# Attention stage of a hybrid block: maxima ahead of the wait for weights, far norms on ScalarE, batch 1 projected between the first scores, weight searches spread

## The chip, the cores and the metric

The kernel runs on one core of one Trainium2 chip. The core has five engines with instruction queues of their own: TensorE (PE, matrix products into PSUM), VectorE (DVE), ScalarE (ACT), GpSimd (POOL) and SyncE (SP, which issues transfers). Semaphores order them. The metric is the time of one execution on the device in microseconds (us), lower is better.

## The reference

The input x has 4 batches of 512 tokens with 128 features. Four layers follow, each on a layer norm and with a residual:

```
x = x + attn_a(layernorm(x))   # 16 heads of 8, rotary q and k, causal softmax, Wo, bo
x = x + ffn(layernorm(x))      # sigmoid gate, top 2 of 8 experts, plus one shared expert, 512 wide
x = x + attn_b(layernorm(x))   # projection, 3-tap convolution, scan over 512 steps, gate
x = x + ffn(layernorm(x))
```

Only the first layer is touched, and in it the preparation of the expert weights, which runs behind it: each weight is scaled by a power of two that follows from the largest absolute weight, and split into a high and a low fp16 part.

## The kernel before

**Pairs.** The attention loop runs over 32 pairs of heads (`PAIRS`; n = 8 a + p is pair p of batch a). For each pair TensorE makes the scores twice: `scores(n, u)` with a query per partition, from which VectorE takes each query's maximum (`row_max`, L1827), and `scores_T(n, u)` with a key per partition (L1300), from which ScalarE takes exponentials (`exps`, L941). The maximum reaches the second form as two more rows of the query tile `q1T`: VectorE splits it into two bf16 words (`split_max`, L1836), TensorE turns them (`turn_max`, L1287), VectorE copies them out of PSUM (`copy_max`, L1842), and SyncE places them with two small transfers (`place_max`, L617). `scores(n + 2)` run two pairs ahead. `weigh_values` (L1325) multiplies exponentials and values, `weighed_T` and `divide` finish every second pair.

**Slots.** All these units pass through three PSUM slots in one fixed order (`ring_order`); a unit can be made when the unit three places earlier has been read.

**Batches.** For each batch a the norm's statistics (`norm_stats`, VectorE, L1786 to L1794), an inverse root (`inverse_root`, GpSimd, L722), the norm itself (`norm_apply`, VectorE, four instructions, L1800), its transposes (`pre_tokens`, L1245), and projections to queries and keys (`pre_rows`, L1253) and values (`pre_values`, L1259) come ahead of its pairs. ScalarE copies them out (L950, L956, L963, L969); GpSimd rotates queries and keys (`rope`, L760 to L769) and SyncE places them (`place`, L597). Batch 0 comes before the loop; the dictionaries `XN_IN`, `Q_IN`, `K_IN`, `V_IN` and `STATS_IN` say in which pair the others have each step. Batch 1 has its norm and queries in pair 0 and its keys and values in pair 1.

**Weights.** ScalarE issues eight loads (`ffn_loads`, L989), two of them of 2304 KB. VectorE searches 16 pieces for the largest weight (`find_tops`, L1873; `TOPS_TO` says how far it is at each pair), GpSimd takes the maximum over partitions, VectorE sets the scales (pairs 11 and 12), then ScalarE makes one high piece a pair (`take_high_weights`, from pair 13) and VectorE one low piece (`take_low_weights`, L1886, from pair 14). SyncE's program waits for all eight loads once (L632), and then in each pair places the maxima and issues one or two `fill` transfers (L622) into a table in DRAM, whose source `grids` is one of the eight loads.

**Warm-up.** TensorE multiplies zeros (`warm_up`, L1356) where it has nothing to do at the start.

## Time and profile before

| | us |
|---|---|
| median of three runs | 598.1 (596.56 to 599.43) |
| profiled execution | 597.18 |
| its span | 595.4 |
| TensorE busy | 490.5 (82%) |
| VectorE busy | 446.6 (75%) |
| ScalarE busy | 323.2 (54%) |
| GpSimd busy | 270.5 (45%) |
| mean granted clock of TensorE | 0.911 |

Times within the program are from the start of the span. Busy time is an average over stages with different limits. A row that begins with two numbers is of a timeline: start, duration, engine, line, operation, out<-in, count, and in brackets the engine's idle time before it and what ended that. A q behind an engine marks its issue of a transfer.

### The profile page before, as it was taken

The page shows a single profiled execution, that of the slowest core. Times are in us where ns is not written, and L with a number is a line of the kernel's source. Part 1 is how long each engine was busy: PE and PEld are TensorE (multiplying, and loading weights), DVE is VectorE, ACT ScalarE, POOL GpSimd, SP SyncE. Part 2 cuts the span into 40 slices and gives each one's busy share as a digit, 9 for nine tenths or more (in the row PEclk, how much of TensorE's full clock was granted, in tenths as well). Part 3 has the DMA queues.
Part 4 walks back from the last instruction along what each step waited for, and adds up shares of the span by engine and source line. Part 5 has one row for each costly group of instructions (what it writes and reads, how often), then busy time and mean ns, then how long its engine had stood idle before and what let it go on. Part 6 is the DMA issues. An engine that isn't in the chain of part 4 may idle for free.

```text
span 595.4 us, 14183 instructions
## 1 busy us (share of the span) xinstructions
PE 490.5 (82%) x4964; PEld 321.3 (54%) x4965; DVE 446.6 (75%) x1206; ACT 323.2 (54%) x465; POOL 270.5 (45%) x244
## 2 busy tenths in 40 slices
PE   7728696898888887777989999778999996999940
PEld 2314354565565554653558898423445653889830
DVE  5634979767878986878738998389989874799846
ACT  1204254455667666335728888334576780788830
POOL 5401918004400000858733776556344773368760
PEclk8857799799999999677989999996999998999995
DMA  4873142333432236301146966299100113686716
GB/s 121 236 269 84 37 139 78 96 87 109 110 93 81 64 99 203 109 27 42 46 129 218 283 216 194 75 247 192 24 22 15 36 42 120 201 281 199 236 50 202
DMA packets 85706, 76.11 MB, mean 128 GB/s; under 512 B 9645, under 2 KB 72614, under 8 KB 85382
## 3 DMA queue, kind: packets, MB, share of 16 engines
q1 hardware_dynamic: 76320, 57.86, 35.6%
q0 software_dynamic: 4544, 9.38, 4.6%
q10 hardware_dynamic: 4774, 7.98, 3.8%
q8 instruction: 41, 0.67, 0.5%
q14 instruction: 27, 0.22, 0.1%
HBM read 37.88 MB, written 30.88 MB: 115 GB/s over the span
## 4 chain that ended last, share of the span: by engine, by line
PE 29%; DVE 8%; issue 4%; POOL 4%; DMA 3%; ACT 2%; SPq 1%; POOLq 0%; DVEq 0%; ACTq 0%
PE ps L1565 8%; PE ps L1579 6%; PE ps L1580 3%; PE ps L1559 3%; POOL rows_dram L861 3%; PE ps L1435 2%; DMA arena<-y_dram 2%; PE ps L1553 1%; DVE x_all L2132 1%; PE ps L1513 1%; DVE x_all L2128 1%; PE ps L1641 1%; PE ps L1651 1%; DMA y_dram<-arena,goes_to 1%; DVE stats L1786 1%
## 5 line engine op out<-in xcount | busy, mean ns | idle before, releaser
L1827 DVE TENSOR_REDUCE max_words<-ps 128x2 f32<-128x256 f32 (+3 forms) x128 | 100.4, 814 | 35.2 <-PE ps L1278 34.4
L941 ACT ACTIVATE probs<-ps 128x768 f32<-128x768 f32 (+1 forms) x96 | 81.2, 886 | 82.6 <-PE ps L1305 82.4
L870 POOL DMA_INDIRECT y_dram<-arena,goes_to x78 | 92.4, 1185 | 63.7 <-DVE goes_to L2091 33.8
L722 POOL TENSOR_TENSOR rstd<-var_eps,minus_half 128x4 f32<-128x4 f32 x16 | 17.5, 1093 | 157.8 <-DVE var_eps L1794 157.8
L861 POOL DMA_INDIRECT rows_dram<-probs,idx x64 | 67.7, 1058 | 23.7 <-issue 18.3
L1117 ACT ACTIVATE arena<-ps,up_back 128x512 f32<-128x512 f32 x78 | 53.5, 686 | 32.5 <-PE ps L1565 32.2
L1565 PE MATMUL ps<-arena 128*128 128x128 f16 x936 | 64.9, 219 | 0.3
L2103 DVE SCALAR_TENSOR_TENSOR probs<-arena,hid_scale,probs 128x512 f16<-128x512 f32 x78 | 58.6, 751 | 8.3 <-ACT probs L1122 4.2
L1565 PEld LDWEIGHTS ps<-arena 128*128 128x128 f16 x936 | 58.7, 98 | 10.1 <-issue 0.9
L1579 PE MATMUL ps<-w,probs 128*128 x312 | 60.1, 273 | 3.3 <-DVE probs L2103 3.0
L1122 ACT ACTIVATE probs<-arena,hid_scale 128x512 f16<-128x512 f32 x78 | 56.3, 722 | 2.6
L1300 PE MATMUL ps<-heads_arena 64*128 64x512 bf16 (+3 forms) x256 | 37.8, 310 | 23.0 <-DMA heads_arena<-max_rows 9.7
L1580 PE MATMUL ps<-w,probs 128*128 x312 | 55.8, 219 | 0.0
L1435 PE MATMUL ps<-w,ident_f 128*128 128x512 f16 x144 | 40.3, 399 | 9.6 <-issue 4.5
L1273 PE MATMUL ps<-heads_arena 62*128 62x128 bf16 (+3 forms) x256 | 39.2, 323 | 9.0 <-DVE max_words L1827 5.9
L1325 PE MATMUL ps<-probs,v_tok 128*32 128x256 f32 (+3 forms) x512 | 43.4, 456 | 2.6 <-ACT probs L941 2.6
L2111 DVE TENSOR_REDUCE arena<-ps 128x128 f32<-128x256 f32 x78 | 33.1, 424 | 9.2 <-PE ps L1580 2.8
L1278 PE MATMUL ps<-mask_qk,neg_eye 64*128 64x128 bf16 x512 | 36.7, 229 | 0.0
L1579 PEld LDWEIGHTS ps<-w,probs 128*128 128x128 f16 x312 | 30.5, 98 | 7.8 <-issue 4.9
L1300 PEld LDWEIGHTS ps<-heads_arena 64*128 64x128 bf16 x256 | 12.5, 94 | 36.0 <-issue 16.5
L1305 PE MATMUL ps<-mask_kq,neg_eye 64*128 64x128 bf16 x512 | 31.9, 220 | 0.0
L1073 ACT ACTIVATE arena<-ps,b,up_back 128x512 f32<-128x512 f32 x32 | 23.1, 771 | 14.1 <-DVE arena L2076 7.7
(240 smaller groups left out, 1046.0 us busy)
## 6 DMA issues: line engine op xcount, KB each, us to landing
arena<-weights_dram SPq DMA_DIRECT2D x78, 256.0 KB
rows_dram<-grids SPq DMA_DIRECT2D x64, 260.0 KB, 3.8
heads_arena<-q_words SPq DMA_DIRECT2D x45, 128.0 KB, 2.4
qk_sb<-rows_dram SPq DMA_DIRECT2D x78, 65.0 KB
arena<-in_w ACTq DMA_DIRECT2D x2, 2304.0 KB
weights_dram<-w SPq DMA_DIRECT2D x2, 1152.0 KB, 8.3
arena<-y_dram SPq DMA_DIRECT2D x16, 128.0 KB, 5.0
arena<-y_dram ACTq DMA_DIRECT2D x16, 128.0 KB, 5.4
```

Of the source, the lines that this page charges most:

```text
L861: nc.gpsimd.indirect_dma_start(rows_dram[r].ap(), bass.IndirectOffsetOnAxis(ap=idx[:, r, b, t, k:k + 1], axis=0), xrow_words_of(r, b)[:, t ...
L870: nc.gpsimd.indirect_dma_start(y_dram.ap(), bass.IndirectOffsetOnAxis(ap=goes_to[:, n % AT_GO:n % AT_GO + 1], axis=0), y_t[:, n % YT, :], ...
L941: nc.scalar.activation(probs[:, n % 2, :, PROB_AT[u]:PROB_AT[u] + size], ps[:, of:of + 2, 0:size], ACT.Exp).then_inc(slot_free[slot_of(("T ...
L1117: nc.scalar.activation(hid_t[:, n % HT, :], ps[:, of, :], ACT.Gelu, scale=up_back[:]).then_inc(bank_free[of], 1)
L1122: nc.scalar.activation(hid16_t[:, n % HT, 0, :], hid_t[:, n % HT, :], ACT.Identity, scale=hid_scale[:]).then_inc(high_t_ready, 1)
L1300: pe.matmul(ps[:, to + h, o:o + size], kT[rows, a % 2, p, j * P:(j + 1) * P], q1T[rows, a % 2, p, j * P:L], start=True, stop=False)
L1435: pe.matmul(ps[:, to, :], ident_f16[:], w1[:, 0, 0, :], start=True, stop=True, skip_group_check=True)
L1565: mm = pe.matmul(ps[:, to, c * P:(c + 1) * P], w1t[:, s % WT, w, c * P:(c + 1) * P], xgT[:, n % GT, v, :], start=False, stop=(v == 1), ski ...
L1579: pe.matmul(halves, hid16_t[:, n % HT, 0, c * P:(c + 1) * P], parts, start=(c == 0), stop=False, skip_group_check=True)
L1580: mm = pe.matmul(halves[:, 0, :], hid16_t[:, n % HT, 1, c * P:(c + 1) * P], parts[:, 0, :], start=False, stop=(c == C - 1), skip_group_che ...
L1827: ins = nc.vector.tensor_reduce(max_words[:, n % 2, :, t], ps[:, of:of + 2, o:o + keys], AX.X, ALU.max)
L2103: nc.vector.scalar_tensor_tensor(hid16_t[:, n % HT, 1, :], hid_t[:, n % HT, :], hid_scale[:], hid16_t[:, n % HT, 0, :], ALU.mult, ALU.subt ...
```

## The change

Five things are changed. SyncE's wait for the loads moves from ahead of pair 0's maxima to behind pair 2's, and the fills start there (50 instead of 54 run within the loop, the others after the first expert stage). Batch 1 is normalised, turned and projected to queries and keys between the scores of pairs 0 and 1. The norms of batches 1 to 3 are applied by ScalarE (`far_apply`), as x times the root plus a shift, which GpSimd makes as a product (`far_root`). `copy_max` moves from VectorE to ScalarE. The 16 searches are spread over pairs 2 to 13 instead of 2 to 8, and scales and split pieces come later. More zeros are multiplied: 10 instead of 6 twice in the warm-up, and 8 in the slot of the first `scores_T`.

```diff
-TOPS_TO = [0, 0, 0, 2, 5, 8, 11, 14, 15] + [16] * (PAIRS - 8)
+TOPS_TO = [0, 0, 0, 1, 2, 4, 5, 6, 8, 9, 10, 12, 13, 14] + [16] * (PAIRS - 13)
+HIGH_FROM, LOW_FROM = 17, 18
+PIECES_TO = [0, 1, 2, 3, 4, 6, 7, 8, 9, 10, 12, 13, 14, 15, 16, 16]
...
-XN_IN = {0: 1, 2: 2, 10: 3}
-Q_IN = {0: 1, 3: 2, 11: 3}
-K_IN = {1: 1, 4: 2, 12: 3}
+APPLY_IN = {1: 2, 9: 3}
+XN_IN = {2: 2, 10: 3}
+Q_IN = {3: 2, 11: 3}
+K_IN = {4: 2, 12: 3}
...
-EARLY_FILLS = 2 * PAIRS - len(SLOTS_IN)
+FILLS_FROM = 2
+EARLY_FILLS = 2 * (PAIRS - FILLS_FROM) - len(SLOTS_IN)
...
-    order += [("S", n, u) for n in range(2) for u in range(3)]
+    order += [("S", 0, u) for u in range(3)]
+    order += [("xn", 1), ("S", 1, 0), ("q", 1), ("S", 1, 1), ("S", 1, 2), ("k", 1)]
...
-            sp.wait_ge(ffn_in, 16 * len(ffn_loads))
             filled_to = 0
             for n in range(PAIRS):
                 place_max(n)
                 if n in SLOTS_IN:
                     place_some(*SLOTS_IN[n])
...
+                if n == FILLS_FROM:
+                    sp.wait_ge(ffn_in, 16 * len(ffn_loads))
+                if n >= FILLS_FROM:
...
-            inverse_root(1)
+
+            def far_root(a):
+                inverse_root(a)
+                pool.wait_ge(rstd_ready, a + 1)
+                nc.gpsimd.tensor_tensor(shift[:, a], mean[:, a], rstd[:, a], ALU.mult).then_inc(far_shift, 1)
+
+            far_root(1)
...
+            def far_apply(a):
+
+                act.wait_ge(slot_full[slot_of(("xn", a - 1))], filled(("xn", a - 1)))
+                act.wait_ge(far_shift, a)
+                for t in range(TT):
+                    nc.scalar.activation(xn[:, t, :], x_all[:, a, t, :], ACT.Identity, bias=shift[:, a, t:t + 1],
+                                         scale=rstd[:, a, t:t + 1]).then_inc(xna_ready, 1)
+
+            def copy_max(n):
+                act.wait_ge(max_turned, n + 1)
+                if n >= 2:
+                    act.wait_ge(max_placed[n % 2], 32 * (n // 2))
+                nc.scalar.copy(max_rows[:, n % 2, :], half_bank(n)[0:4 * TT, 0:P]).then_inc(max_copied, 1)
...
+            act.wait_ge(pads_set, 3)
+            pre_values(0)
+            far_apply(1)
             for dst, src in ffn_loads:
                 nc.scalar.dma_start(whole(dst), src).then_inc(ffn_in, 16)
-            act.wait_ge(pads_set, 3)
-            pre_values(0)
+            pre_tokens(1)
+            copy_max(0)
+            pre_queries(1)
+            pre_keys(1)
             for n in range(PAIRS):
                 a, p = divmod(n, HP)
+                if n + 1 < PAIRS:
+                    copy_max(n + 1)
                 exps(n, 0)
...
+                if n in APPLY_IN:
+                    far_apply(APPLY_IN[n])
+                if n >= HIGH_FROM:
...
                 to = give(("T", n, u))
+                if n == 0 and u == 0:
+                    zero_products(ps[:, to, :], 8)
                 if u == 0:
                     pe.wait_ge(max_placed[n % 2], 32 * (n // 2 + 1))
...
-                warm_up(6)
+                warm_up(10)
...
-            for n in range(2):
-                for u in range(3):
-                    scores(n, u)
+            for u in range(3):
+                scores(0, u)
+            pre_tokens(1)
+            scores(1, 0)
             turn_max(0)
+            pre_rows(1, "q")
+            scores(1, 1)
+            scores(1, 2)
+            pre_rows(1, "k")
...
-                if n in XN_IN:
-                    norm_apply(XN_IN[n], x_all[:, XN_IN[n]], xn, xna_ready)
...
-                if n == 8:
+                if n == 13:
                     join_tops()
-                if n == 11:
+                if n == 15:
                     set_bounds()
-                if n == 12:
+                if n == 16:
                     set_scales()
```

SyncE, from its last load before the loop to pair 2, before (the placing of maxima reads `max_rows`, a fill reads `grids`):

```order
L611 DMA conv<-in_conv 128x6
L617 DMA heads_arena<-max_rows 2x4x128 [waits max_copied,ffn_in]
L617 DMA heads_arena<-max_rows 2x4x128
L622 DMA rows_dram<-grids 128x4x130 x2
L617 DMA heads_arena<-max_rows 2x4x128 [waits max_copied]
```

And now:

```order
L617 DMA conv<-in_conv 128x6
L623 DMA heads_arena<-max_rows 2x4x128 [waits max_copied]
L623 DMA heads_arena<-max_rows 2x4x128
...
L628 DMA rows_dram<-grids 128x4x130 [waits ffn_in]
L628 DMA rows_dram<-grids 128x4x130
```

The wait for `ffn_in` stood on the first maxima; six transfers, the maxima of three pairs, stand ahead of it now.

ScalarE, from the end of batch 0's parts to pair 1, before (`in_w`, `in_b` and the like are the weight loads, `xnT` the copy of turned tokens, `q_words` of queries or keys, `probs` the exponentials):

```order
L934 DMA heads_arena<-q_words 16x8x512 x3
L989 DMA wg<-in_wg 128x8
...
L989 DMA counts<-in_counts 128x256
L969 COPY v_tok<-ps 128x32x8 x2
L941 ACTIVATE probs<-ps 128x2x512
L941 ACTIVATE probs<-ps 128x2x384 x2
L950 COPY xnT<-ps 128x512
L956 ACTIVATE q_words<-ps 128x1024
```

And now:

```order
L948 DMA heads_arena<-q_words 16x8x512 x3
L997 COPY v_tok<-ps 128x32x8 x2
L971 ACTIVATE xn<-x_all,shift,rstd 128x128 x4
L1020 DMA wg<-in_wg 128x8
...
L1020 DMA counts<-in_counts 128x256
L964 COPY xnT<-ps 128x512
L978 COPY max_rows<-ps 16x128
L984 ACTIVATE q_words<-ps 128x1024
L991 COPY q_words<-ps 128x1024
L978 COPY max_rows<-ps 16x128
L955 ACTIVATE probs<-ps 128x2x512
```

Values and the norm of batch 1 come ahead of the eight issues, and the copies of batch 1's projections and of two pairs' maxima ahead of the first exponential.

TensorE, from the last warm-up (L1396) to the first `scores_T` (L1340), now (L1311 and L1316 are `scores`, L1283 transposes, L1291 projections, L1325 the turn of maxima):

```order
L1311 MATMUL ps<-heads_arena 128x512 x2
L1316 MATMUL ps<-mask_qk,neg_eye 128x128 x4
L1283 MATMUL ps<-ident,xn 128x128 x4
...
L1325 MATMUL ps<-ident,max_words 16x128
L1291 MATMUL ps<-xnT,wqkv 128x512 x2
...
L1291 MATMUL ps<-xnT,wqkv 128x512 x2
...
L1325 MATMUL ps<-ident,max_words 16x128
L1396 MATMUL ps<-weighed 128x512 x8
L1340 MATMUL ps<-heads_arena 128x512 x2
```

Transposes and both projections of batch 1, which stood behind pair 0's `scores_T`, stand ahead of them, and the eight products of zeros between.

## Rows read from the trace of the kernel before

**Rows 1.** Engines by stretch: length, busy PE, PEld, DVE, ACT, POOL, clock, DMA share, GB/s
```profile
25.84:33.82 7.98, 6.58 (x68) 3.64 (x68) 6.74 (x13) 0.59 (x2) 3.47 (x3) 0.50 1.05 407
...
44.36:62.03 17.67, 15.83 (x152) 8.64 (x150) 9.35 (x26) 8.35 (x12) 4.44 (x3) 0.78 0.30 76
62.03:76.40 14.37, 8.53 (x79) 4.84 (x77) 12.05 (x15) 3.50 (x5) 12.41 (x8) 0.64 0.14 39
76.40:89.46 13.06, 12.03 (x148) 6.78 (x146) 10.96 (x20) 7.45 (x9) 1.29 (x1) 1.00 0.57 161
89.46:116.84 27.38, 20.57 (x278) 12.81 (x276) 23.29 (x49) 11.06 (x15) 13.47 (x9) 0.88 0.29 81
116.84:142.99 26.15, 24.13 (x310) 15.14 (x308) 17.31 (x43) 14.71 (x21) 2.57 (x2) 0.99 0.37 104
142.99:169.74 26.75, 22.49 (x355) 14.66 (x353) 22.47 (x39) 17.86 (x26) 12.47 (x7) 1.00 0.39 107
169.74:236.26 66.52, 57.30 (x882) 37.21 (x880) 52.90 (x108) 43.39 (x59) 0.00 (x0) 1.00 0.35 100
```

**Rows 2.** Timeline, SyncE, TensorE and ScalarE at the first maxima
```profile
41.11 1.24 SPq L617 DMA_DIRECT2D heads_arena<-max_rows  x2
...
43.50 0.61 PE L1300 MATMUL ps<-heads_arena 64*128 64x512 bf16 x2 [9.68 <-DMA heads_arena<-max_rows]
...
44.36 1.02 ACT L941 ACTIVATE probs<-ps 128x1024 f32<-128x1024 f32 x1 [17.93 <-PE ps L1305]
```

**Rows 3.** Timeline, norms and searches on VectorE, a wait of TensorE
```profile
65.29 6.13 DVE L1800 TENSOR_SCALAR xn<-x_all,mean,rstd 128x128 f32<-128x128 f32 x4
...
92.77 2.06 DVE L1873 TENSOR_REDUCE tops_part<-arena 128x1 f32<-128x576 f32 x3
...
108.22 0.39 PE L1273 MATMUL ps<-heads_arena 62*128 62x512 bf16 x2 [0.85 <-DVE max_words L1827]
...
125.95 1.11 DVE L1800 TENSOR_SCALAR xn<-x_all,mean,rstd 128x128 f32<-128x128 f32 x4
```

**Rows 4.** Timeline, GpSimd after the reduction over partitions
```profile
127.15 1.27 POOL L742 TENSOR_TENSOR x_all<-x_all,bo 128x512 f32<-128x512 f32 x1 [12.74 <-DVE xn L1800]
```

**Rows 5.** Timeline, the start's steps, two projections, a norm on ScalarE
```profile
17.41 5.35 PE L1356 MATMUL ps<-weighed 128*128 128x512 bf16 x23 [0.64 <-DVE rope_c L1814]
...
21.66 0.79 ACTq L989 DMA_DIRECT2D wg<-in_wg  x1
...
21.87 1.01 POOL L722 TENSOR_TENSOR rstd<-var_eps,minus_half 128x4 f32<-128x4 f32 x1 [11.69 <-DVE var_eps L1794]
...
25.21 0.46 ACTq L989 DMA_DIRECT2D counts<-in_counts  x1
...
26.82 3.02 DVE L1827 TENSOR_REDUCE max_words<-ps 128x2 f32<-128x256 f32 x4 [5.12 <-PE ps L1278]
...
49.00 3.57 PE L1253 MATMUL ps<-xnT,wqkv 128*128 128x512 f32 x4 [0.77 <-ACT xnT L950]
...
56.67 1.98 PE L1253 MATMUL ps<-xnT,wqkv 128*128 128x512 f32 x4
...
459.47 1.65 ACT L1040 ACTIVATE heads_arena<-x_all,shift,rstd 128x128 f32<-128x128 f32 x4 [1.79 <-POOL shift L800]
```

**Rows 6.** VectorE's copies of maxima: ns min/median/max, first and last start
```profile
L1842 DVE COPY max_rows<-ps x32: 202/202/205, 31.0 to 229.6; 16x128 bf16<-16x128 bf16 x32
```

**Rows 7.** Timeline, last low piece and TensorE's wait in the stage after
```profile
228.91 0.81 DVE L1886 SCALAR_TENSOR_TENSOR w<-arena,down_scale,w 128x576 f16<-128x576 f32 x1
...
245.70 0.60 PE L1468 MATMUL ps<-gate_rows,ones 2*128 2x32 f32 x2 [2.12 <-DVE gate_rows L2201]
```

**Rows 8.** Issues, 25 to 28: count, KB each, median us to landing
```profile
conv<-in_conv SPq DMA_DIRECT2D x1, 3.0 KB, 16.0
```

**Rows 9.** Queues of ScalarE (q10) and SyncE (q1), 32 to 38: packets, MB, share
```profile
q10 hardware_dynamic: 292, 2.38, 96.8%
q1 hardware_dynamic: 290, 0.06, 4.9%
```

More of the change, by code:

```diff
@@ L445, in hybrid_block_kernel @@
         pool_step = sem("pool_step")
+        far_shift = sem("far_shift")
         tops_part_ready = sem("tops_part_ready")
@@ L637, in _ @@
                     place_some(*SLOTS_IN[n])
-                for r, i, start, rows in fills[filled_to:filled_to + (1 if n in SLOTS_IN else 2)]:
-                    fill(r, i, start, rows)
-                filled_to += 1 if n in SLOTS_IN else 2
+                if n == FILLS_FROM:
+                    sp.wait_ge(ffn_in, 16 * len(ffn_loads))
+                if n >= FILLS_FROM:
+                    for r, i, start, rows in fills[filled_to:filled_to + (1 if n in SLOTS_IN else 2)]:
+                        fill(r, i, start, rows)
+                    filled_to += 1 if n in SLOTS_IN else 2
             assert filled_to == EARLY_FILLS
@@ L778, in _ @@
             add_bias(0)
-            inverse_root(2)
+            far_root(2)
             add_bias(1)
@@ L783, in _ @@
             rope(2)
-            inverse_root(3)
+            far_root(3)
             pool.wait_ge(tops_found, 1)
@@ L1008, in _ @@
                     pre_values(V_IN[n])
-                if 13 <= n < 29:
-                    take_high_weights((n - 13) // PIECES, (n - 13) % PIECES)
+                if n in APPLY_IN:
+                    far_apply(APPLY_IN[n])
+                if n >= HIGH_FROM:
+                    for piece in range(PIECES_TO[n - HIGH_FROM], PIECES_TO[n - HIGH_FROM + 1]):
+                        take_high_weights(piece // PIECES, piece % PIECES)
             def take2(unit):
@@ L1350, in project, with zero_products, warm_up @@
                 mm.then_inc(slot_full[slot_of(("wo", a))], 1)
-            def warm_up(products):
+            def zero_products(to, products):
                 zeros = weighed[:].bitcast(BF16)
                 for _ in range(products):
-                    pe.matmul(ps[:, Q2_BANK, :], zeros[:, 0:P], zeros[:, 0:L], start=True, stop=True, skip_group_check=True)
+                    pe.matmul(to, zeros[:, 0:P], zeros[:, 0:L], start=True, stop=True, skip_group_check=True)
+            def warm_up(products):
+                zero_products(ps[:, Q2_BANK, :], products)
             pe.wait_ge(warm_ready, 1)
@@ L1938, in _ @@
             dve.wait_ge(x_loaded[1], 16)
-            norm_stats(x_all[:, 1], pre_link)
-            for u in range(3):
-                row_max(0, u)
-            split_max(0)
-            row_max(1, 0)
-            copy_max(0)
-            row_max(1, 1)
-            row_max(1, 2)
-            split_max(1)
+            norm_stats(x_all[:, 1], pre_link, minus=True)
+            for n in range(2):
+                for u in range(3):
+                    row_max(n, u)
+                split_max(n)
             for n in range(PAIRS):
@@ L1951, in _ @@
                 if ahead:
-                    row_max(n + 2, 0)
-                if n + 1 < PAIRS:
-                    copy_max(n + 1)
-                if ahead:
-                    row_max(n + 2, 1)
-                    row_max(n + 2, 2)
+                    for u in range(3):
+                        row_max(n + 2, u)
                     split_max(n + 2)
@@ L1966, in _ @@
                     dve.wait_ge(x_loaded[STATS_IN[n]], 16)
-                    norm_stats(x_all[:, STATS_IN[n]], pre_link)
+                    norm_stats(x_all[:, STATS_IN[n]], pre_link, minus=True)
                 for piece in range(TOPS_TO[n], TOPS_TO[n + 1]):
                     find_tops(piece // PIECES, piece % PIECES)
-                if n == 8:
+                if n == 13:
                     join_tops()
-                if n == 11:
+                if n == 15:
                     set_bounds()
-                if n == 12:
+                if n == 16:
                     set_scales()
-                if 14 <= n < 30:
-                    take_low_weights((n - 14) // PIECES, (n - 14) % PIECES)
+                if n >= LOW_FROM:
+                    for piece in range(PIECES_TO[n - LOW_FROM], PIECES_TO[n - LOW_FROM + 1]):
+                        take_low_weights(piece // PIECES, piece % PIECES)
                 if n == 30:
```

5 lines of the change are left out of this document (removed).

## The prediction

> **What bounds the kernel now.** I read the page's slices first: TensorE is 82% busy over the span, but its row of clock and busy digits has holes only in the first fifth and at the turns between stages. So I cut the attention loop into stretches with the view that sums engines over windows [rows 1]. The edges, after the first, are the starts of the first exponential of pairs 0, 2, 3, 5, 9, 13, 18 and 31, so a row's length is also the time of its pairs: 17.67 us for two pairs at the start, 14.37 for pair 2 alone, 27.38 for pairs 5 to 8, but 66.52 for the last thirteen, 5.12 each. The reader is to see that early pairs cost two to three times late ones, and that the early stretches have a granted clock below 1.00.
>
> Then the timeline around the first hole [rows 2]: TensorE stands 9.68 us until the maxima of pair 0 have landed in the query tile. SyncE issued that transfer only at 41.11, though the maxima were ready ten microseconds earlier; ahead of it in SyncE's program stands the wait for all weight loads. Then the four VectorE and TensorE rows of pairs 2 to 10 [rows 3]: the norm of batch 2 takes VectorE 6.13 us where the same four instructions for batch 3 take 1.11; GpSimd is busy 12.41 of pair 2's 14.37 us with the rotation of batch 1 [rows 1] and waited for batch 3's norm [rows 4]. And three searches for the largest weight put 2.06 us into one pair [rows 3].
>
> **The change, part by part.** The sum is made against the profiled execution, 597.18 us with a span of 595.4; the median of the runs shown is 598.1, 0.9 more.
>
> *Start, up to pair 0's first exponential.* What sets it now is no longer the weights but a chain over four engines, from durations in [rows 5]. The maxima of pair 0 end on VectorE at 26.82 + 3.02 = 29.8; split, turn and copy put SyncE's issue at about 31. The landing took 43.50 - 41.11 = 2.4 us from issue [rows 2], so the maxima would be there at 33.4, plus what the weights in flight add (below). Meanwhile ScalarE: GpSimd's root ends at 22.9; the new product of mean and root isn't in the trace, between nothing and another root's 1.01, I take 0.3, as it is one operation on 128x4; four far norms at the later kernel's 1.65; the eight weight issues, 25.67 - 21.66 = 4.0, now 3.2 us later, until 28.9. Then TensorE projects batch 1's queries after the turn at 30.1, 1.98 us, ScalarE takes them (1.02, as for 1024 columns in [rows 2]), the keys follow in the same slot, 1.98, and 1.02 again: 36.2. The eight zero products cost 5.35 / 23 = 0.23 each, 1.9, and nothing hides them, as I have the maxima there before: 38.1. The exponential started 0.86 after its scores [rows 2]: 38.9 against 44.36, **-5.5**. If the granted clock is 0.50 here as now, projections take 3.57, and start and zero products come 5.1 later: 44.0, so the end of this term is -0.4.
>
> *Pairs 0 and 1.* Normalising, turning and projecting batch 1 leave them; values stay. TensorE's clock was 0.78 there. At the late pairs' 5.12 they take 10.2 for 17.67: **-7.5** (bounds: -9 without pair 0's missing value products, -4 with 1.2 GHz in half of it). SyncE's wait for the weights now stands behind pair 2's maxima; queued behind it are the fills, which nobody needs before the scatter, and pair 3's maxima. The weights landed 19.4 us after their first issue [rows 2, 5]; 24.9 + 19.4 = 44.3 is ahead of those maxima, due some 4 us later, and of VectorE's first search, which waits for the weights in pair 2.
>
> *Pair 2.* ScalarE has done the norm during pair 1, so TensorE goes straight to its transposes. Late pair 5.12 plus 1.3 for them is 6.4 for 14.37: **-8.0**. The Trainium skill ("ScalarE: Activation LUTs", Rules for kernel authors) says of multiplies and adds that VectorE is to do them rather than ScalarE. By that rule the norm stays where it takes 1.11 and the change gives away 0.5 us a batch; by the rows of this case it took 6.13 there beside GpSimd, and ScalarE's 1.65 has idle time to lie in. The sum goes by the rows.
>
> *Pairs 3 and 4*: the same projections of batch 2, 13.06: **0**.
>
> *Pairs 5 to 8.* One or two searches a pair, 0.7 each, for three. VectorE's load then fits into a pair of 5.12, except pair 7, which has the statistics of batch 3 and two searches, 1.5 over: 22.0 for 27.38. But in the stretch before, TensorE was busy 20.57 of 27.38 and its clock then fell (0.88 over the stretch); it waited 0.85 and more for VectorE at 108 [rows 3]. Pair 7 keeps such a wait, so I take the fall as staying, 3.0: **-2.4** (-5.4 without it).
>
> *Pairs 9 to 17.* Spread searches for none, no weight splitting in pairs 13 to 17, norm 3 off VectorE: pairs 9 to 12 -0.3; five pairs at 5.12 plus 0.4 for values, 26.0 for 26.75: together **-1.1**. The reduction over partitions has only two pairs, ten microseconds, between its input and VectorE's wait for the bounds; its own time lies between a row too short to trust and the 12.74 in which GpSimd next did nothing [rows 4], so from 0 to 3 us of stall; I take 0.
>
> *Pairs 18 to 30.* VectorE loses its copies of maxima, 0.20 each [rows 6]; on ScalarE they take between that and a norm's 0.41, and ScalarE is idle 23 of 66.52 us. VectorE ends last in about half of the pairs only, so 1.3 at most there, and less where a copy overlaps the next reduction: **-0.9** (0 to -2.6). The split weights move four pairs later; the first store of weights waits for it, but stands behind all maxima anyway.
>
> *Tail.* Two pieces of low weights, 0.81 each, now stand ahead of the statistics of the next stage; VectorE is the late one there, as TensorE waits 2.12 for it at 245.70 [rows 7]: **+1.5** (0 to 1.6). After that nothing changes but four fills that move behind the first expert stage, where only the second scatter waits for them, a stage later.
>
> Sum: -5.5 - 7.5 - 8.0 - 2.4 - 1.1 - 0.9 + 1.5 = -23.9, to 573.3 in the profile's terms; as 0.9 is inside the spread of the runs, I forecast **573**.
>
> **The rivals.** *The maxima land behind the weights* (582 to 585). For it: small loads that SyncE issued just ahead of the weights took 16.0 us to land [rows 8]. Then pair 0's maxima land at 31 + 16 = 47, the first exponential is at 47.9, 9 later than forecast, and TensorE starts cold, up to 3 more. Against it: those loads stood behind two batches of x in the same queue, and while the weights run, the two queues pass packets one for one, 290 and 292 [rows 9]; by the time of the maxima SyncE's queue should be nearly empty. The Trainium skill ("DMA: Bandwidth & Descriptors", Queues, rings and completion order) says that each DMA engine takes turns between queues at whole packets. By that rule maxima with nothing ahead of them lose about one weight packet and land near 34 (an estimate), by the row's 16.0 at 47; the trace's 290 to 292 agrees with the rule. I give it 0.14.
>
> *The clock holds through pairs 7 and 8* (570): less waiting than before in pairs 5 and 6 speaks for it. 0.24.
>
> *TensorE works at 1.2 GHz through the start* (578 to 581): the first scores still follow a short wait, and at 26 to 34 the clock was 0.50 after one [rows 1]. The longer warm-up speaks against it. 0.13.
>
> *Slower than before.* If TensorE fell to 1.2 GHz in the loop and stayed there: it is busy 57.30 / 13 = 4.4 us a late pair, so a pair would take some 3.7 more. It costs more than the change brings from seven pairs on that are now at full clock; eight would give 573 + 8 x 3.7 = 603. Pairs with spread searches make TensorE busier, not idler, so 0.03.
>
> *The change does less than it says*: if the norm on ScalarE is held up by GpSimd as on VectorE, pair 2 keeps 4.5 us: 578. ScalarE's norms later in the program give no sign of that. 0.05.
>
> **How the numbers follow.** Forecast 0.41, rivals 0.14, 0.24, 0.13, 0.03, 0.05. The range takes in the clock that holds with some of the bounds that reach lower, 566, and the late maxima up to 583; it leaves out the upper end of those, the slow rival, and gains that I didn't see. Faster by over 0.5% (about 3 us, what a measurement can tell from none): 0.96; within: 0.01; slower: 0.03.
>
> **What would show it.** The first exponential at 39, not 44 or 48; no wait of TensorE for maxima before pair 0; pair 2 at 6 to 7 us with four norms of 0.4 on ScalarE; pairs 5 to 8 in 22 to 25 us, with or without a clock below 1.00; pairs 18 to 30 within 2 us of 66.5; the stage after attention as long as before plus 1.5. The prediction falls if the maxima's transfer takes over 5 us to land, or if the clock is 0.50 for long after pair 1.

## The result and the profile after

| | us |
|---|---|
| kernel before, median of 8 runs beside it | 598.24 (596.56 to 599.43) |
| changed kernel, median of 8 runs | 582.95 (580.04 to 586.19) |
| ratio, with its 95% interval | 0.9746 (0.9716 to 0.9777) |
| profiled execution of the changed kernel, and its span | 583.16, 581.4 |
| mean granted clock of TensorE in it | 0.928 |

The change is faster by 2.5%, some 15 us, where 25 were forecast: 573 was too low by 10, and the median lies at the upper edge of the range, 583. First the page's list of engines for the changed kernel (busy time, share of the span, instructions). TensorE's busy time is nearly that of before, so what was won is waiting; VectorE has 6.6 us less work than before and ScalarE 11.1 more.

```profile
PE 492.0 (85%) x4979; PEld 323.8 (56%) x4981; DVE 440.0 (76%) x1162; ACT 334.3 (57%) x509; POOL 271.1 (47%) x247
```

Now the changed kernel in the stretches of [rows 1] (length, busy PE, PEld, DVE, ACT, POOL, clock, DMA share, GB/s). The edges are again first exponentials: of pairs 0, 2, 3, 5, 8, 9, 16, 17, 18 and 31. A clock of 1.00 is the upper of TensorE's two levels, 2.4 GHz, and 0.50 the lower, 1.2 GHz; what lies between is a mean over the stretch.

```profile
41.00:51.21 10.21, 8.88 (x140) 5.58 (x138) 9.47 (x20) 7.61 (x15) 6.60 (x5) 1.00 0.20 56
51.21:56.86 5.65, 5.13 (x79) 3.58 (x77) 5.15 (x8) 3.76 (x7) 5.42 (x4) 1.00 0.35 100
56.86:69.92 13.06, 12.20 (x148) 6.78 (x146) 9.31 (x16) 7.76 (x12) 6.31 (x5) 1.00 0.58 163
69.92:85.87 15.95, 12.69 (x203) 7.76 (x199) 15.08 (x28) 8.71 (x14) 12.75 (x8) 1.00 0.37 103
85.87:95.65 9.78, 7.96 (x75) 5.34 (x77) 6.57 (x12) 3.31 (x5) 0.53 (x2) 0.65 0.20 56
95.65:135.80 40.15, 35.89 (x511) 22.64 (x507) 30.30 (x49) 25.64 (x41) 3.68 (x3) 1.00 0.38 108
135.80:147.46 11.66, 7.68 (x75) 5.14 (x77) 9.02 (x20) 3.31 (x5) 11.27 (x7) 0.71 0.18 48
147.46:153.11 5.65, 5.13 (x79) 3.62 (x77) 3.28 (x5) 4.43 (x9) 0.00 (x0) 1.00 0.43 120
153.11:220.02 66.91, 57.35 (x882) 37.22 (x880) 52.82 (x91) 48.28 (x75) 0.00 (x0) 1.00 0.34 96
```

Two rows stick out. Pair 8 takes 9.78 at a clock of 0.65, and pair 16 takes 11.66 at 0.71, with GpSimd busy for all but 0.39 of it. Pair 16 was an ordinary pair of 5.21 before. Against the terms of the prediction, from the two profiled executions:

| stretch | before | after | difference | forecast |
|---|---|---|---|---|
| up to pair 0's first exponential | 44.36 | 41.00 | -3.4 | -5.5 |
| pairs 0 and 1 | 17.67 | 10.21 | -7.5 | -7.5 |
| pair 2 | 14.37 | 5.65 | -8.7 | -8.0 |
| pairs 3 and 4 | 13.06 | 13.06 | 0.0 | 0 |
| pairs 5 to 8 | 27.38 | 25.73 | -1.7 | -2.4 |
| pairs 9 to 17 | 52.90 | 57.46 | **+4.6** | -1.1 |
| pairs 18 to 30 | 66.52 | 66.91 | +0.4 | -0.9 |
| from pair 31 on | 359.1 | 361.3 | +2.2 | +1.5 |
| sum | | | -14.0 | -23.9 |

Some rows of the changed kernel's timeline (start, duration, engine, line, operation, in brackets the engine's idle time before and what ended it):

```profile
31.10 6.99 SPq L623 DMA_DIRECT2D heads_arena<-max_rows  x4
...
40.45 0.39 PE L1340 MATMUL ps<-heads_arena 64*128 64x512 bf16 x2 [1.65 <-DMA heads_arena<-max_rows]
...
49.18 1.65 ACT L971 ACTIVATE xn<-x_all,shift,rstd 128x128 f32<-128x128 f32 x4
...
87.33 0.39 PE L1311 MATMUL ps<-heads_arena 62*128 62x512 bf16 x2 [1.51 <-DVE max_words L1875]
...
125.06 0.39 POOL L800 PARTITION_ALL_REDUCE bounds<-tops  x1 [38.59 <-DVE tops L1921]
132.50 1.26 POOL L750 TENSOR_TENSOR x_all<-x_all,bo 128x512 f32<-128x512 f32 x1 [7.05 <-issue]
...
133.72 2.39 DVE L1933 SCALAR_TENSOR_TENSOR bounds<-bounds 128x1 f32<-128x1 f32 x1
133.74 2.35 POOL L768 TENSOR_TENSOR rope_c<-q_words,k_words 128x1024 f32<-128x1024 f32 x1
...
136.06 2.33 POOL L769 TENSOR_TENSOR rope_s<-q_words,k_words 128x1024 f32<-128x1024 f32 x1
...
136.14 2.27 DVE L1935 TENSOR_SCALAR bounds<-bounds 128x4 f32<-128x4 f32 x1
...
138.45 0.17 DVE L1936 TENSOR_SCALAR powers<-bounds 128x4 int32<-128x4 int32 x1
...
139.73 0.61 PE L1311 MATMUL ps<-heads_arena 62*128 62x512 bf16 x2 [3.97 <-DVE max_words L1875]
```

Three readings. The maxima of pair 0 are issued at 31.10, as forecast, but land at 40.45 and not at 33.4: [rows 2] had 41.11 and 43.50. The norm of batch 2, 6.13 us on VectorE in [rows 3], is 1.65 on ScalarE in pair 1. And in pair 15 VectorE sets the bounds for the weights: two instructions on one and four elements a partition that take 2.39 and 2.27 us, and end at 136.11 and 138.41, just when GpSimd's first two rotation instructions of batch 3 do (136.09 and 138.39). Behind them wait the maxima of pair 18, and TensorE 3.97 us for these. In the kernel before, the same two instructions ran ten microseconds ahead of that rotation:

```profile
131.70 0.15 DVE L1891 SCALAR_TENSOR_TENSOR bounds<-bounds 128x1 f32<-128x1 f32 x1
131.89 0.17 DVE L1893 TENSOR_SCALAR bounds<-bounds 128x4 f32<-128x4 f32 x1
```

### The profile page after: what moved, and what is told of

It is laid out like the page before. It is cut to its first block, busy times and chain, and to the rows that moved or that the text cites. A ratio compares the mean times of both kernels' runs of the same rounds, so it can differ in the third digit from the quotient of the medians.

```text
span 581.4 us, 14218 instructions
## 1 busy us (share of the span) xinstructions
PE 492.0 (85%) x4979; PEld 323.8 (56%) x4981; DVE 440.0 (76%) x1162; ACT 334.3 (57%) x509; POOL 271.1 (47%) x247
## 4 chain that ended last, share of the span: by engine, by line
PE 30%; DVE 8%; POOL 4%; issue 3%; DMA 3%; ACT 2%; SPq 1%; POOLq 0%; DVEq 0%; ACTq 0%
PE ps L1613 9%; PE ps L1627 6%; PE ps L1607 3%; PE ps L1628 3%; POOL rows_dram L875 3%; PE ps L1483 2%; DMA arena<-y_dram 2%; PE ps L1601 1%; DVE x_all L2165 1%; DVE x_all L2161 1%; PE ps L1561 1%; PE ps L1689 1%; PE ps L1699 1%; DMA y_dram<-arena,goes_to 1%; DVE stats L1834 1%
## 5 line engine op out<-in xcount | busy, mean ns | idle before, releaser
L1875 DVE TENSOR_REDUCE max_words<-ps 128x2 f32<-128x256 f32 (+3 forms) x128 | 98.1, 817 | 24.6 <-PE ps L1316 24.4
L1613 PEld LDWEIGHTS ps<-arena 128*128 128x128 f16 x936 | 59.4, 98 | 10.2 <-issue 1.1
L1340 PE MATMUL ps<-heads_arena 64*128 64x512 bf16 (+3 forms) x256 | 37.7, 308 | 14.4 <-ACT probs L955 8.0
L1311 PE MATMUL ps<-heads_arena 62*128 62x128 bf16 (+3 forms) x256 | 37.0, 308 | 9.7 <-DVE max_words L1875 8.2
L1316 PE MATMUL ps<-mask_qk,neg_eye 64*128 64x128 bf16 x512 | 34.8, 220 | 0.0
L1627 PEld LDWEIGHTS ps<-w,probs 128*128 128x128 f16 x312 | 30.5, 98 | 7.5 <-issue 4.7
L1483 PEld LDWEIGHTS ps<-w,ident_f 128*128 128x128 f16 x144 | 13.9, 104 | 31.3 <-issue 12.5
L1628 PEld LDWEIGHTS ps<-w,probs 128*128 128x128 f16 x312 | 30.5, 98 | 0.0
```

What stands on the lines that cost most here:

```text
L1483: pe.matmul(ps[:, to, :], ident_f16[:], w1[:, 0, 0, :], start=True, stop=True, skip_group_check=True)
L1613: mm = pe.matmul(ps[:, to, c * P:(c + 1) * P], w1t[:, s % WT, w, c * P:(c + 1) * P], xgT[:, n % GT, v, :], start=False, stop=(v == 1), ski ...
L1627: pe.matmul(halves, hid16_t[:, n % HT, 0, c * P:(c + 1) * P], parts, start=(c == 0), stop=False, skip_group_check=True)
L1628: mm = pe.matmul(halves[:, 0, :], hid16_t[:, n % HT, 1, c * P:(c + 1) * P], parts[:, 0, :], start=False, stop=(c == C - 1), skip_group_che ...
L1875: ins = nc.vector.tensor_reduce(max_words[:, n % 2, :, t], ps[:, of:of + 2, o:o + keys], AX.X, ALU.max)
```

## The experiments

Ratios are to runs of the kernel before on the same chip (median 599.6 to 600.5 there). 598.24 times the ratio sets a run beside the 583 above.

| run | ratio to before, 95% interval | median us |
|---|---|---|
| the change | 0.9746 (0.9716 to 0.9777) | 582.95 |
| bounds_clear: bounds set ahead of the rotation | 0.9659 (0.9593 to 0.9725) | 578.73 |
| before_bounds_rope: kernel before, bounds beside the rotation | 1.0111 (1.0039 to 1.0184) | 606.01 |
| scan_behind: scan loads behind the maxima | 0.9748 (0.9685 to 0.9810) | 583.94 |
| weights_behind: weight loads after batch 1's keys | 0.9805 (0.9751 to 0.9859) | 587.01 |
| wait_back: SyncE's wait ahead of the maxima again | 0.9825 (0.9768 to 0.9882) | 589.10 |
| before_wait_moved: kernel before, only that wait moved | 0.9929 (0.9876 to 0.9982) | 594.40 |
| zeros_out: without the added zero products | 0.9744 (0.9670 to 0.9819) | 584.91 |
| norm_dve: far norms on VectorE | 0.9868 (0.9787 to 0.9949) | 593.50 |
| copy_dve: copies of maxima on VectorE | 0.9728 (0.9673 to 0.9784) | 583.50 |
| one_search_7: statistics of batch 3 in pair 5 | 0.9813 (0.9739 to 0.9886) | 588.53 |
| best_a: bounds clear, no search in pair 7, split a pair earlier | 0.9572 (0.9529 to 0.9615) | 572.56 |
| best_b: the same, second half of the weight loads later | 0.9594 (0.9547 to 0.9642) | 573.80 |

### Pair 16: the bounds beside GpSimd's rotation

**bounds_clear** keeps everything of the change but the place of batch 3's projections, and so of its rotation:

```diff
-XN_IN = {2: 2, 10: 3}
-Q_IN = {3: 2, 11: 3}
-K_IN = {4: 2, 12: 3}
+XN_IN = {2: 2, 13: 3}
+Q_IN = {3: 2, 14: 3}
+K_IN = {4: 2, 15: 3}
...
                 if n == 15:
                     set_bounds()
-                if n == 16:
                     set_scales()
```

> The changed kernel, with batch 3's transposes and projections three pairs later (pairs 13 to 15) and the scales set in pair 15 as the bounds are, so that GpSimd rotates batch 3 after VectorE has set them. Theory (GpSimd's rotation holds VectorE's small instructions): the two instructions on the bounds take 0.15 to 0.17 us instead of 2.39 and 2.27, TensorE doesn't wait 3.97 us in pair 16, its clock stays at 1.00 there, pair 16 falls from 11.66 to between 5.2 and 6, and the whole from 583 to 576 to 578. Rival (the reduction over partitions is what comes late): the wait moves to the bounds in pair 15 whatever GpSimd does, the whole stays at 582 to 584.

Its timeline on VectorE, and its rows by stretch for pairs 8 and 16:

```profile
128.51 0.15 DVE L1933 SCALAR_TENSOR_TENSOR bounds<-bounds 128x1 f32<-128x1 f32 x1
128.69 0.17 DVE L1935 TENSOR_SCALAR bounds<-bounds 128x4 f32<-128x4 f32 x1
```

```profile
85.31:92.35 7.04, 4.93 (x75) 3.35 (x77) 5.98 (x12) 3.27 (x5) 0.53 (x2) 1.00 0.28 77
132.81:138.13 5.32, 4.80 (x75) 3.30 (x73) 4.82 (x7) 3.18 (x6) 5.24 (x3) 1.00 0.39 106
```

Pair 16 is back at 5.32 with the clock at 1.00, although GpSimd rotates through all of it (5.24 busy): the rotation alone does no harm, the two small instructions beside it do. The reduction over partitions is not what comes late, since its result was there two microseconds before the bounds were set, as GpSimd's next instruction began at 126.38. The median fell less than the profiled execution did, to 578.7: that execution, 573.64, was the fastest of the four, and part of its gain is pair 8, which took 7.04 there for 9.78 (below). The interval of the ratio just overlaps the change's, so it is pair 16 in the trace, and the next run, that carry the argument.

**before_bounds_rope** makes the same collision in the kernel before (bounds in pair 13, scales in 14, the split from pairs 15 and 16):

```diff
-                if n == 11:
+                if n == 13:
                     set_bounds()
-                if n == 12:
+                if n == 14:
                     set_scales()
...
```

> The kernel before, with the bounds set in pair 13 and the scales in pair 14 instead of 11 and 12, beside GpSimd's rotation of batch 3, and the split of the weights two pairs later. Theory (the rotation holds VectorE's small instructions): the two on the bounds take about 2.3 us each instead of 0.15 and 0.17, the pair with them gets 4 to 6.5 longer, the whole 598 + 5 + 1.5 for the later last piece, 603 to 606. Rival: only the later piece counts, 598 to 600.

VectorE's rows there, then the stretch of pair 14:

```profile
147.10 0.14 DVE L1891 SCALAR_TENSOR_TENSOR bounds<-bounds 128x1 f32<-128x1 f32 x1
147.28 2.33 DVE L1893 TENSOR_SCALAR bounds<-bounds 128x4 f32<-128x4 f32 x1
```

```profile
149.01:159.38 10.37, 7.97 (x75) 5.20 (x77) 7.93 (x21) 3.06 (x4) 6.91 (x5) 0.67 0.20 54
```

One of the two was held, as the other happened to start where one rotation instruction ended (147.15) and the next had not begun (147.23). TensorE then waited 1.96 us, its clock was 0.67 over the pair, and the pair took 10.37 for 5.20. So 2.3 us of VectorE became 5.2 of the pair. The whole is 1.1% slower, as expected.

### The start: what holds pair 0's maxima for nine microseconds

**scan_behind** takes everything of SyncE's queue away that stands between the batches of x and the maxima:

```diff
-            for dst, src in scan_loads:
-                sp.dma_start(whole(dst), src).then_inc(scan_in, 16)
...
                 if n == FILLS_FROM:
                     sp.wait_ge(ffn_in, 16 * len(ffn_loads))
+                    for dst, src in scan_loads:
+                        sp.dma_start(whole(dst), src).then_inc(scan_in, 16)
```

> The changed kernel, with SyncE's five loads for the scan issued in pair 2, behind its wait for the weights, instead of ahead of pair 0's maxima. Theory (the maxima stand behind those loads' packets in SyncE's own queue, each of which takes turns with a weight packet): pair 0's maxima land 2.5 to 5 us after their issue at 31 instead of 9.3, the eight zero products become the bound, the first exponential comes at 39.3 to 39.6 instead of 41.0; the whole 1 to 2 us faster, 581 to 582. Rival (the weights hold up every transfer that runs beside them, whatever its queue has ahead): landing 8 to 10 us after issue, first exponential at 41, the whole 583.

The queues' packets in that run (queue, packets, MB, share), from 28 to 35, where no packet of SyncE's queue (q1) moved:

```profile
q10 hardware_dynamic: 318, 2.93, 100.5%
q8 instruction: 1, 0.02, 1.0%
```

then from 35 to 39:

```profile
q10 hardware_dynamic: 160, 1.54, 91.2%
q1 hardware_dynamic: 15, 0.00, 0.4%
```

and TensorE's first use, with the transfer issued at 31.16:

```profile
40.09 0.39 PE L1340 MATMUL ps<-heads_arena 64*128 64x512 bf16 x2 [1.22 <-DMA heads_arena<-max_rows]
```

The theory of the own queue falls: with nothing ahead of them the maxima still take 8.9 us, and for nearly four of these no packet of theirs moves at all while the weights' do. When they do move, they go singly: from 35.2 to 37.8 the trace has 8 packets in q1 and 64 in q10, which are all weight rows of 18 KB (1.18 MB together), in four steps of 0.7 us with 2 packets of q1 and 15 or 16 rows each.

**weights_behind** takes the other suspect away.

```diff
-            for dst, src in ffn_loads:
-                nc.scalar.dma_start(whole(dst), src).then_inc(ffn_in, 16)
             pre_tokens(1)
             copy_max(0)
             pre_queries(1)
             pre_keys(1)
+            for dst, src in ffn_loads:
+                nc.scalar.dma_start(whole(dst), src).then_inc(ffn_in, 16)
```

> The changed kernel, with ScalarE's eight weight loads issued after batch 1's keys are taken (about 37) instead of at 24. Both theories on the maxima (own queue, or the weights beside) expect them to land 2.5 to 4 us after their issue at 31 and the first exponential at 39.3 to 39.6. The price: the weights land some 19 us after 37, at 56, so that VectorE's first search in pair 2 and SyncE's wait ahead of pair 3's maxima come 2 to 6 us late. The whole 582 to 587.

Queue q1 from 31 to 33.5, and TensorE's first `scores_T`, which now follows the zero products without a wait:

```profile
q1 hardware_dynamic: 20, 0.00, 0.8%
```

```profile
36.78 1.90 PE L1396 MATMUL ps<-weighed 128*128 128x512 bf16 x8 [0.17 <-ACT q_words L991]
38.62 0.39 PE L1340 MATMUL ps<-heads_arena 64*128 64x512 bf16 x2
```

All packets of the maxima are through by 33.5, and the first exponential comes at 39.68. So it is the weights that hold them. The price came mostly elsewhere than expected: pair 1's maxima were copied at 39.52, 2.79 after ScalarE could have, as eight issues stood ahead of the copy, and pairs 0 to 2 took 5.94, 6.75 and 6.56 for 4.40, 5.81 and 5.65.

**wait_back** and **before_wait_moved** say what the moved wait is worth, in the changed kernel and alone. The first puts `sp.wait_ge(ffn_in, ...)` back ahead of the loop, the second moves it (and the fills) in the kernel before.

```diff
+            sp.wait_ge(ffn_in, 16 * len(ffn_loads))
             filled_to = 0
             for n in range(PAIRS):
                 place_max(n)
...
-                if n == FILLS_FROM:
-                    sp.wait_ge(ffn_in, 16 * len(ffn_loads))
```

> The changed kernel, with SyncE's wait for the weights back ahead of pair 0's maxima (the fills stay from pair 2 on). Theory (the weights hold up the maxima anyway, wait or not): maxima issued at about 41.3 when the weights have landed, there at 43.7, first exponential at 44.2 instead of 41.0; TensorE waits 5 us and its clock is 0.50 for part of pairs 0 and 1, 1 to 4 more; the whole 587 to 590. Rival (the wait was worth the 10 us between 31 and 41): the first exponential at 48 or later, the whole above 591.

> The kernel before, with only SyncE's wait for the weights moved behind pair 2's maxima, and the fills with it. Theory: pair 0's maxima, issued at 31 instead of 41, land when the weights have, at 39 to 41 as in the changed kernel, so the first exponential comes at 39.5 to 42 instead of 44.36; pairs 0 to 2 stay at 17.7 and 14.4 us as batch 1 and the norm of batch 2 still lie in them; the whole 594 to 596. Rival (the moved wait is what the change brings): pairs 0 to 2 get shorter too, the whole below 590.

TensorE's first use in wait_back, and the same stretches of pairs 0 and 1, and 2, in before_wait_moved:

```profile
44.19 0.60 PE L1339 MATMUL ps<-heads_arena 64*128 64x512 bf16 x2 [5.44 <-DMA heads_arena<-max_rows]
```

```profile
42.16:59.98 17.82, 15.98 (x152) 8.64 (x150) 9.36 (x26) 8.34 (x12) 4.44 (x3) 0.77 0.11 31
59.98:74.41 14.43, 8.60 (x79) 4.91 (x77) 12.01 (x15) 3.50 (x6) 12.40 (x8) 0.65 0.14 39
```

With the wait back the first exponential comes at 45.05, 4.1 later, and pairs 0 and 1 take 11.36 at a clock of 0.76: 0.8% in all, with intervals that just overlap. Moved alone, the wait brings 0.7%: the first exponential comes 2.2 earlier in the profiled executions, and pairs 0 to 2 stay as in [rows 1]. So the wait itself was worth some 4 us, and the 16 us in pairs 0 to 2 come from the other parts.

**zeros_out** leaves the eight zero products ahead of the first `scores_T` out, and four in each of the last two warm-ups.

> The changed kernel, without the eight products of zeros ahead of the first scores with a key per partition, and with 6 instead of 10 in the two last warm-ups. Theory (TensorE's waits decide its clock): the first exponential stays at 41, as the maxima land at 40.4, but the clock is 0.50 in part of 26 to 51, and batch 1's projections (1.98 each) or pairs 0 and 1 (10.2) get 2 to 5 longer; the whole 584 to 588. Rival (the other work keeps the clock up): no difference, 583.

It has the same ratio as the change. The clock did fall, to 0.76 from 25.5 to 39.69 and 0.84 in pairs 0 and 1 (10.81 for 10.21), but the start came earlier too, 39.69 for 41.00, so the zeros seem to give and take about the same. How much of the 1.31 is theirs can't be told: the change and the four profiled kernels whose start is the same as its have the first exponential between 39.90 and 41.17. The loss of 2 to 5 that was expected is not there.

### The norm of batch 2

**norm_dve** applies the far norms on VectorE, with the same root and shift:

```diff
-APPLY_IN = {1: 2, 9: 3}
+APPLY_IN = {}
...
+            def dve_apply(a):
+                dve.wait_ge(slot_full[slot_of(("xn", a - 1))], filled(("xn", a - 1)))
+                dve.wait_ge(far_shift, a)
+                for t in range(TT):
+                    nc.vector.tensor_scalar(xn[:, t, :], x_all[:, a, t, :], rstd[:, a, t:t + 1], shift[:, a, t:t + 1],
+                                            ALU.mult, ALU.add).then_inc(xna_ready, 1)
...
+                if n in XN_IN:
+                    dve_apply(XN_IN[n])
```

> The changed kernel, with the norms of batches 2 and 3 applied by VectorE in pairs 2 and 10 (x times the root plus the same shift) instead of by ScalarE in pairs 1 and 9. Theory (GpSimd's rotation of batch 1 holds VectorE): four instructions of 1 to 2 us each for batch 2, 4 to 7 together, 1.1 for batch 3; pair 2 from 5.65 to 10 to 14 us, the whole 587 to 592. Rival (the norm is only work moved to an idle engine): pair 2 gets 1.1 longer, the whole 583 to 585.

```profile
53.43 6.25 DVE L1855 TENSOR_SCALAR xn<-x_all,rstd,shift 128x128 f32<-128x128 f32 x4
```

The norm of batch 2 takes 6.25 again, beside GpSimd's rotation of batch 1 (45.90 to 59.6), and pair 2 takes 14.63 for 5.65. The median is 593.5, 1.2% above the change. This is the largest part of the gain that a run shows by itself.

### Pair 8: a wait, and the clock behind it

**one_search_7** was to lighten pair 7, by moving batch 3's statistics to pair 5 and one search to pair 8:

```diff
-STATS_IN = {0: 2, 7: 3}
-TOPS_TO = [0, 0, 0, 1, 2, 4, 5, 6, 8, 9, 10, 12, 13, 14] + [16] * (PAIRS - 13)
+STATS_IN = {0: 2, 5: 3}
+TOPS_TO = [0, 0, 0, 1, 2, 4, 5, 6, 7, 9, 10, 12, 13, 14] + [16] * (PAIRS - 13)
```

> The changed kernel, with the statistics of batch 3 in pair 5 instead of 7 and one search instead of two in pair 7 (two in pair 8). Theory (what VectorE has in pair 7 makes TensorE wait 1.51 us at 87.33, and the clock falls after that wait): the wait falls below 0.5, the clock stays at 1.00, pair 8 takes 6.5 to 7.2 instead of 9.79, the whole 580. Rival (a wait elsewhere makes the clock fall): pairs 5 to 8 stay at 25 to 26, the whole 583.

VectorE and, last, TensorE in that run:

```profile
74.30 1.61 DVE L1837 TENSOR_TENSOR mean_sum<-stats 128x4 f32<-128x4 f32 x1
...
76.09 0.91 DVE L1840 TENSOR_SCALAR mean<-mean_sum 128x4 f32<-128x4 f32 x1
...
77.10 2.10 DVE L1842 SCALAR_TENSOR_TENSOR var_eps<-sq_sum,mean_dif 128x4 f32<-128x4 f32 x1
...
80.85 0.61 PE L1311 MATMUL ps<-heads_arena 62*128 62x512 bf16 x2 [5.58 <-DVE max_words L1875]
```

Pair 8 fell to 5.20, but the statistics had come to lie beside the rotation of batch 2 (68.80 to 82.5), and three instructions of 0.17 took 1.61, 0.91 and 2.10. Pair 6 took 13.50 for 5.83. That is the mechanism of pair 16 a third time, which I had made myself; the median, 588.53, is above the change's, with intervals that overlap.

**best_a** leaves the statistics in pair 7 and takes both searches out of it, on top of bounds_clear, with the split of the weights one pair earlier:

```diff
-TOPS_TO = [0, 0, 0, 1, 2, 4, 5, 6, 8, 9, 10, 12, 13, 14] + [16] * (PAIRS - 13)
-HIGH_FROM, LOW_FROM = 17, 18
+TOPS_TO = [0, 0, 0, 1, 2, 4, 5, 6, 6, 7, 9, 10, 12, 14] + [16] * (PAIRS - 13)
+HIGH_FROM, LOW_FROM = 16, 17
-PIECES_TO = [0, 1, 2, 3, 4, 6, 7, 8, 9, 10, 12, 13, 14, 15, 16, 16]
+PIECES_TO = [0, 1, 2, 3, 4, 6, 7, 8, 9, 10, 12, 13, 14, 15, 16, 16, 16]
...
```

> The kernel with batch 3 projected later and the scales in pair 15 (as in the run on the bounds), with no search in pair 7 (two each in pairs 9, 11, 12 and 13), and the split of the weights one pair earlier (from pairs 16 and 17). Theory (VectorE's load in pair 7 makes TensorE wait 1.5 us in pair 8, and the clock falls after it in some executions): the wait falls below 0.6 us, pair 8 takes 5.3 to 6.5 instead of 7.0 to 9.8, with the clock at 1.00; one piece fewer after the last pair, 0.8; the whole 573 to 576. Rival (the clock falls after any such wait, wherever searches lie): pair 8 keeps 7 to 10, the whole 577 to 579.

```profile
85.86:91.59 5.73, 4.93 (x75) 3.35 (x77) 4.67 (x10) 3.27 (x6) 0.53 (x2) 1.00 0.34 95
```

Pair 8 takes 5.73 with the clock at 1.00, and TensorE waits 0.19 there instead of 1.51. Of the eight profiled kernels that keep the change's searches and statistics in pair 7, one, bounds_clear, came out of that wait with the clock at 1.00 (7.04 for the pair); the others, the change among them, took 8.6 to 10.1. The two without searches in pair 7 took 5.73. The median, 572.56, is 4.3% below before and 1.8% below the change, with intervals that don't touch.

**best_b** issues the last four of the eight weight loads after pair 0's maxima are copied:

```diff
-            for dst, src in ffn_loads:
+            for dst, src in ffn_loads[:4]:
                 nc.scalar.dma_start(whole(dst), src).then_inc(ffn_in, 16)
             pre_tokens(1)
             copy_max(0)
+            for dst, src in ffn_loads[4:]:
+                nc.scalar.dma_start(whole(dst), src).then_inc(ffn_in, 16)
```

> The same as the run just above, with four of the eight weight loads, the second large one first, issued after pair 0's maxima are copied (31) instead of at 26. Theory (the weights' packets hold up the maxima, whatever SyncE's queue has ahead): the first large load ends at about 33.5, pair 0's maxima land by 35 instead of 40, the eight zero products are the bound, the first exponential comes at 39.4 instead of 41.0; pair 1's maxima meet the second load and land by 44; the whole 1 to 1.6 us less than above, 571.5 to 574.5. Rival (the second load only moves the delay to pair 1's maxima): pair 0 begins 1.5 earlier and lasts 1.5 longer, no difference.

It tells nothing on the split: ScalarE issued the second large load at 30.44, 0.3 ahead of SyncE's maxima, so these had the same weights ahead of them, and TensorE used them at 40.03. A later issue was not tried.

### Copies of maxima

**copy_dve** puts `copy_max` back on VectorE, between its first and second reduction of the pair two ahead, as in the kernel before.

> The changed kernel, with the maxima copied out of PSUM by VectorE as before. Theory (VectorE ends last in about half of the late pairs): odd pairs from 18 on go from 4.53 back to 4.65, and the pairs at which VectorE ends last from 5 to 8 get 0.2 to 1.0 longer; the whole 584 to 586. Rival (ScalarE's copy is as late as VectorE's): no difference, 583.

The whole can't be told from the change. In the trace pairs 18 to 30 take 67.75 for 66.91 (the row of after above), so the copies on ScalarE are worth 0.84 there, 0.12 in each of seven pairs.

## Why the prediction was off

**The start (-5.5 forecast, -3.4 measured).** The chain over the engines came out nearly as worked out: maxima issued at 31.1, batch 1's keys taken at 36.84, the clock at 1.00. What failed is the landing, which "took 43.50 - 41.11 = 2.4 us from issue", "plus what the weights in flight add", with that addition put near nothing for a queue that is nearly empty. It was 9.35 in place of 2.4, over the 5 us that the prediction had named as a sign of its fall. The rival "the maxima land behind the weights" had the right cause and, with 47, too late a time; the truth lay between, as the weights ended near 39. It made the zero products harmless: TensorE waits another 1.65 behind them.

The reading of [rows 9] on which this rested was wrong. The 292 packets of q10 hold 2.38 MB, so at most 129 of them can be weight rows of 18 KB; the others are small, and 290 to 292 does not show that small packets and rows pass one for one. The Trainium skill ("DMA: Bandwidth & Descriptors", Queues, rings and completion order) describes what an engine drains from one queue at a turn as a packet of several descriptors; I read it as one packet of the profile's counts, one weight row. scan_behind's trace agrees with single ones where packets of the maxima move: two at each step of 0.7 us, while 15 or 16 rows pass. Four such steps are some 3 of the nine microseconds. Why the first packet comes four microseconds after issue is not shown by the runs.

**Pairs 0 to 4 (-7.5, -8.0, 0 forecast; -7.5, -8.7, 0 measured).** Right in mechanism, and near in size. The 10.2 of pairs 0 and 1 is in part luck, as it was taken as two late pairs of 5.12 and is made of 4.40 and 5.81. norm_dve shows the mechanism of pair 2, and before_wait_moved that the moved wait gives none of it. That the projections ahead of the loop give the 7.5 of pairs 0 and 1 was not tried by itself, and is not shown. The Trainium skill's rule that multiplies and adds go to VectorE ("ScalarE: Activation LUTs", Rules for kernel authors) and the measurement differ here, and the measurement decides: 6.25 us there beside GpSimd, 1.65 on ScalarE. Without GpSimd beside it VectorE took 1.11 [rows 3], as the rule has it.

**Pairs 5 to 8 (-2.4, measured -1.7).** The clock's fall stayed, as taken. Against bounds_clear, where the clock held, it cost 2.7 in pair 8 (9.78 for 7.04), near the 3.0 forecast; but without it the four pairs take 22.99 there, not 22.0. The fall follows a wait of 1.5 us that VectorE's pair 7 makes; best_a removes wait and fall.

**Pairs 9 to 17 (-1.1 forecast, +4.6 measured).** This is the step that failed, and over half of the miss. I looked at what the later searches do to the reduction over partitions, and took its stall as "from 0 to 3 us of stall; I take 0". I did not follow where the bounds themselves go. They moved from pair 11 to 15, and so did the reduction ahead of them on GpSimd, behind which GpSimd's rotation of batch 3 stands. GpSimd comes to that rotation at 133.74 and VectorE, behind the maxima of pair 17, to the bounds at 133.72, so the two instructions of 0.15 and 0.17 run beside the first two rotation instructions, 4.66 us instead of 0.32; TensorE waits 3.97, its clock falls to 0.71 over the pair, and the pair costs 6.4 more. All eight profiled kernels with this order have it, with 11.66 to 12.85 for pair 16. I had read the same effect in the norm of batch 2, 6.13 for 1.11 in [rows 3], and used it for the term where the change takes work away from GpSimd's side, not for the one where it brings work there. bounds_clear and before_bounds_rope show it both ways. The trace of the kernel before has it on a small instruction as well: the split of maxima, 0.17 elsewhere, takes 1.71 there from 144.68, and ends at 146.39 with GpSimd's second rotation instruction of batch 3 (146.36). Without the 6.4 the pairs would have had -1.9; in bounds_clear they take 51.45 (92.35 to 143.80), 1.45 less than before, so the rest of this term was about right.

The Trainium skill ("SBUF — State Buffer", SBUF: two separate sides) states the rule that this step needed: VectorE, in some modes or with two operands in that memory, and GpSimd share a pair of ports under a lock that is held for a whole instruction. The rows agree: the held instructions end within 0.02 us of GpSimd's, at 136.11 and 138.41 against 136.09 and 138.39.

**Pairs 18 to 30 (-0.9 forecast, +0.4 measured).** The copies gave 0.84, as forecast. What I left out is that the split now has 14 pairs for 16 low pieces: two pieces each in pairs 22 and 27. The pairs behind them, 23 and 28, took 5.26 and 5.59 where they took 4.65 and 5.21 before, 1.0 together, though both also have the copies' 0.12.

**The rest (+1.5 forecast, +2.2 measured).** The statistics of the next stage begin 0.17 after pair 31's first exponential and began 1.29 ahead of it: 1.46 later. The other 0.7 can't be put down to the change. before_wait_moved has the program of before from there on, but for four later fills, and takes 361.97 at a clock of 0.90 for 359.11 at 0.92. The rows of both, from pair 31's first exponential to the end, before first:

```profile
236.26:595.37 359.11, 304.55 (x2640) 209.51 (x2636) 275.48 (x857) 211.65 (x314) 208.36 (x196) 0.92 0.47 135
```

```profile
234.27:596.24 361.97, 310.21 (x2640) 212.24 (x2636) 275.92 (x857) 211.56 (x314) 206.83 (x196) 0.90 0.50 137
```

Together the misses of pairs 9 to 17 (5.7), of the start (2.1), of pairs 18 to 30 (1.3), of pairs 5 to 8 and of the end (0.7 each) and the 0.7 more in pair 2 make the 9.9 between -23.9 and -14.0. That the median comes as near as to the edge of the range is luck: the range reached to 583 for the late maxima, which are 2.1 of the 9.9, and the collision in pair 16 was not thought of. best_a, in which pairs 8 and 16 are mended, comes to 572.56, though it too has the late start; that this is the forecast figure shows nothing for the forecast, as best_a is another kernel.

## What to carry to other kernels

Whoever moves an instruction of VectorE, even on four elements, looks at what GpSimd runs where it goes: the price is the rest of GpSimd's instruction, 2.3 us here for 0.17, and a reader's wait behind it can cost the clock as well. A small transfer that must be early is worth keeping away from a bulk load on any queue, not only its own: its own queue being empty didn't help. What it costs to move the load has to be paid for as well: weights_behind had the early maxima and no better median.

## What the runs showed of the hardware that I had not expected

- Two instructions on one and four elements a partition took 2.39 and 2.27 us beside GpSimd's elementwise work and 0.15 and 0.17 without. The split of the maxima, 0.17 alone, took 2.03 beside the rotation of batch 2 in the changed kernel, from 77.02 to 79.05, where GpSimd's instruction ended at 79.03. VectorE's reductions of scores (3.17 for 3.01), its searches (0.74 in either place) and a reciprocal were hardly touched.
- A transfer of 2 KB in an empty queue took 8.9 us to land while 18 KB rows flowed in another queue, and had all its packets through within 2.5 us of issue without them. While its packets moved beside the rows, two of them passed in each 0.7 us, with 15 or 16 rows.
- A wait of TensorE of 1.5 us in pair 8 was followed by a lower clock in seven of eight profiled kernels and not in the eighth; best_a's 0.19 in its place was not.
- The reduction over partitions has a row of 0.39, but GpSimd's next instruction began 7.05 us after it (7.47 in bounds_clear) with no wait named: its real time is likely that long.
